# Mamba-2 mixer with a top-2 expert layer: expert rows loaded as exchanged 32x32 squares and turned by VectorE, landing waits moved to SyncE

## What was changed

A block's 128 rows are no longer loaded as they lie. Four blocks are loaded together by four DMAs, one for each group of 32 columns; each puts the 32x32 squares of the block where a turned block would have them, so that VectorE's transpose, which turns each 32x32 square by itself, ends with the whole block turned. TensorE's transpose, ScalarE's copy out of PSUM and their waits are gone. The weights and token numbers, two words of each row, are loaded into a table `meta` by two DMAs of their own, the first eight blocks' and the rest. SyncE now loads the counts, waits for the landings and raises `m_go`, on which GpSimd waits with a constant.

```diff
-        xin = [carve([ROW]) for _ in range(R8)]
+        xin = [carve([G4 * SUB, S32]) for _ in range(R8 // G4)]       # G4 = SUB = 4, S32 = 32
...
         SyncE
-            for w in range(R8):
-                load_block(0, w)
+            def load_meta(lo, hi, done):
+                sp.dma_start(meta[:, lo:hi, :], sorted_v[lo:hi].rearrange("n p r -> p n r")[:, :, D:ROW]).then_inc(done, 16)
+            def load_blocks(g, w):
+                if from_(g, 1):
+                    sp.wait_ge(m_xg, R8 * (g - 1) + G4 * (w + 1))
+                src = sorted_g[R8 // G4 * g + w]
+                for j in range(SUB):
+                    sp.dma_start(xin[w][S32 * j:S32 * j + S32],
+                                 src[:, S32 * j:S32 * j + S32].rearrange("(m r) c -> r m c", r=S32)).then_inc(m_in[w], 16)
+            load_blocks(0, 0)
+            load_meta(0, R8, m_first)
+            load_blocks(0, 1)
+            load_meta(R8, LIST, m_meta)
             write_rows(QUADS - 2)
             write_rows(QUADS - 1)
-            rolled(sp, BLOCKS, R8, 0, R8, load_block, done=R8)
+            def let_go(g, w):
+                j = R8 * g + w
+                if from_(j, 1):
+                    before_ = sp.value_load(put_wait[0:1, bass.ds(j, 1)], min_val=16, max_val=16 * (LIST // R8 + 1))
+                    if from_(j, 2):
+                        sp.wait_ge(m_out[(w - 2) % R8], 16 * (g + 2 if w >= 2 else g + 1))
+                    sp.wait_ge(m_out[(w - 1) % R8], before_)
+                sp.sem_inc(m_go, 1)
+            def moe(g, w):
+                j = R8 * g + w
+                let_go(g, w)
+                if w % G4 == 1 and before(j, LIST - R8):
+                    load_blocks(g + 1, w // G4)
+            sp.wait_ge(r_put, 1)
+            rolled(sp, BLOCKS, R8, R8, R8, moe)
...
         GpSimd, put(j)
-                if j >= 1:
-                    before_ = gp.value_load(put_wait[0:1, j:j + 1], min_val=16, max_val=16 * (LIST // R8 + 1))
-                    gp.wait_ge(m_out[(j - 2) % R8], landed(j - 2))
-                    gp.wait_ge(m_out[(j - 1) % R8], before_)
+                gp.wait_ge(m_go, j + 1)
                 gp.wait_ge(m_yo, j + 1)
-                gp.wait_ge(m_in[w], 16 * (g + 1))
...
         VectorE
+            def turn_rows(g, w):
+                j = R8 * g + w
+                ve_.wait_ge(m_in[w // G4], 16 * SUB * (g + 1))
+                if from_(j, 2):
+                    ve_.wait_ge(m_h2, j - 1)
+                k = SUB * (w % G4)
+                ve_.transpose(xg[w % 2], xin[w // G4][:, k:k + SUB, :].rearrange("p i c -> p (i c)")).then_inc(m_xg, 1)
...
             fetch(0, 1)
+            turn_rows(0, 0)
+            turn_rows(0, 1)
             gate(QUADS - 1, 1)
             activate(0, 1)
+            turn_rows(0, 2)
...
         TensorE
-                pe.transpose(bank[2][:, 0:P], xin[w][:, 0:D], ident[:, :]).then_inc(m_T, 1)
         ScalarE
-                act.activation(xg[v], bank[2][:, 0:P], ACT.Copy).then_inc(m_xg, 1)
```

More of the change, by code:

```diff
@@ L85, in build @@
     R8 = 8
+    S32 = 32
+    SUB = P // S32
+    G4 = 4
     FILL = 8
@@ L145, in build @@
         put_wait = sb("put_wait", [1, BLOCKS], I32)
+        meta = sb("meta", [P, LIST, 2])
         state = [[sb(f"state{b}{k}", [P, P]) for k in range(2)] for b in range(BATCH)]
@@ L281, in build @@
         c_in = sems("c_copied", 2)
-        m_in = sems("block_in", R8)
-        m_T, m_h1, m_h2, m_o = (sem(n) for n in ("rows_transposed", "h1_ready", "h2_ready", "expert_out_ready"))
+        m_in = sems("blocks_in", R8 // G4)
+        m_first, m_meta = sem("first_block_meta_in"), sem("block_meta_in")
+        m_h1, m_h2, m_o = (sem(n) for n in ("h1_ready", "h2_ready", "expert_out_ready"))
         m_w, m_w3, m_xg, m_s, m_a, m_yo = (sem(n) for n in ("w1_w2_copied", "w3_copied", "rowsT_ready", "silu_ready", "act_ready",
@@ L288, in build @@
         r_put = sem("put_waits_ready")
+        m_go = sem("expert_rows_may_go")
         block = ctx.enter_context(nc.Block())
@@ L300, in build @@
         sorted_v = sorted_rows.rearrange("(n p) r -> n p r", p=P)
+        sorted_g = sorted_rows.rearrange("(n p) r -> n p r", p=G4 * P)
         DECAYS = [(i, h) for i in range(QUADS) for h in range(HEADS)]
@@ L397, in _ @@
             sp.wait_ge(s_xs, CT * QUADS)
-            def load_block(g, w):
+            def load_meta(lo, hi, done):
+                sp.dma_start(meta[:, lo:hi, :], sorted_v[lo:hi].rearrange("n p r -> p n r")[:, :, D:ROW]).then_inc(done, 16)
+            def load_blocks(g, w):
                 if from_(g, 1):
-                    sp.wait_ge(m_out[w], 16 * (g + 1))
-                j = R8 * g + w
-                sp.dma_start(xin[w], sorted_v[j]).then_inc(m_in[w], 16)
-            for w in range(R8):
-                load_block(0, w)
+                    sp.wait_ge(m_xg, R8 * (g - 1) + G4 * (w + 1))
[7 more added lines that the diff above has]
+            load_meta(R8, LIST, m_meta)
             write_rows(QUADS - 2)
             write_rows(QUADS - 1)
-            rolled(sp, BLOCKS, R8, 0, R8, load_block, done=R8)
+            def let_go(g, w):
[13 more added lines that the diff above has]
+            rolled(sp, BLOCKS, R8, R8, R8, moe)
             results_out(sp)
@@ L510, in _ @@
             gp.wait_ge(b_out, 16 * BATCH * QUADS)
-            gp.wait_ge(r_put, 1)
             bound = gp.to_reg(N - 1)
@@ L518, in put @@
                 g, w = j // R8, j % R8
-                if j >= 1:
-                    before_ = gp.value_load(put_wait[0:1, j:j + 1], min_val=16, max_val=16 * (LIST // R8 + 1))
-                    gp.wait_ge(m_out[(j - 2) % R8], landed(j - 2))
-                    gp.wait_ge(m_out[(j - 1) % R8], before_)
+                gp.wait_ge(m_go, j + 1)
                 gp.wait_ge(m_yo, j + 1)
-                gp.wait_ge(m_in[w], 16 * (g + 1))
+                if j == 0:
+                    gp.wait_ge(m_first, 16)
+                elif j == R8:
+                    gp.wait_ge(m_meta, 16)
                 gp.indirect_dma_start(
-                    out=token_rows, out_offset=bass.IndirectOffsetOnAxis(ap=xin[w][:, D + 1:D + 2].bitcast(U32), axis=0),
+                    out=token_rows, out_offset=bass.IndirectOffsetOnAxis(ap=meta[:, j, 1:2].bitcast(U32), axis=0),
                     in_=yo[w], in_offset=None, bounds_check=bound, oob_is_err=False,
@@ L694, in _ @@
             rolled(act, QUADS + 1, 4, 1, 2, scan, done=1)
[L697 to L701, removed]
-                act.activation(xg[v], bank[2][:, 0:P], ACT.Copy).then_inc(m_xg, 1)
-            evac_rows(0, 0)
+            act.wait_ge(m_first, 16)
             def moe(g, w):
@@ L713, in moe @@
                     act.activation(s1[v], bank[v][:, 0:HP], ACT.Silu).then_inc(m_s, 1)
-                if before(j + 1, BLOCKS):
-                    evac_rows(j + 1, w + 1)
                 if from_(j, 1):
@@ L718, in moe @@
                     act.wait_ge(m_o, j)
+                    if fixed(j) and j == R8 + 1:
+                        act.wait_ge(m_meta, 16)
                     if from_(j, R8 + 1):
                         act.wait_ge(m_out[o], 16 * (g + 1 if w >= 1 else g))
-                    act.activation(yo[o], bank[3][:, 0:D], ACT.Copy, scale=xin[o][:, D:D + 1]).then_inc(m_yo, 1)
+                    act.activation(yo[o], bank[3][:, 0:D], ACT.Copy, scale=meta[:, bass.ds(j - 1, 1), 0]).then_inc(m_yo, 1)
             moe(0, 0)
@@ L1060, in moe @@
                     activate(g, w)
+                if before(j + 1, BLOCKS):
+                    turn_rows(g if w < R8 - 1 else g + 1, (w + 1) % R8)
                 if before(j, BLOCKS):
@@ L1229, in scan @@
                         pe.wait_ge(v_bw, q + 1)
-                    else:
-                        pe.wait_ge(m_xg, 3)
                     for m in range(Q):
@@ L1294, in _ @@
             pe.wait_ge(s_z, HEADS * QUADS)
-            turn_rows(0, 0)
             def hidden(to, x, weights):
@@ L1310, in moe @@
                     hidden(bank[v], xg[v], w12[v][:, 0]).then_inc(m_h1, 1)
-                    if before(j + 1, BLOCKS):
-                        turn_rows(g if w < R8 - 1 else g + 1, (w + 1) % R8)
                     if from_(j, 2):
```

## The program it belongs to

```python
# u: (2, 2048, 128), 8 experts, hidden size 341, two experts for each token
x  = u
xn = layernorm(x)
route = softmax over the top 2 of (xn @ gate_w.T), zero for the other experts
for each expert e:
    h = silu(xn @ w1[e].T) * (xn @ w2[e].T)
    moe += route[:, e] * (h @ w3[e].T)
out = x + mamba2(xn, ...) + moe          # mamba2: projections, conv, state scan, gate, norm, projection
```

## The kernel as it stood

| | before |
|---|---|
| median of three runs | 351.36 us |
| the profiled execution: its own time / its span | 352.26 us / 350.5 us |
| busy in the span: TensorE, VectorE, ScalarE, GpSimd | 306.2, 253.8, 182.0, 225.5 us |
| busy from 220 to 260 us: TensorE, VectorE, ScalarE, GpSimd | 39.41, 26.84, 18.89, 30.12 us |
| DMA share from 220 to 260 us, granted clock | 0.46, 1.00 |
| turned rows, TensorE (L1289) | 71 times, 282 ns each |
| block loads (L403), issue to landing | 71 times, 1.9 us |
| first block's transpose starts; last w3 product starts | 176.41 us; 339.34 us |

### One profiled run, no edit

One profiled execution on the slowest core, in us unless ns is written; L12 is line 12 of the kernel. 1 busy time (PEld: TensorE's weight loads), 2 busy tenths in 40 slices (PEclk: granted clock), 3 DMA queues, 4 the chain that ended last, 5 costly groups with the idle time before them and its releaser, 6 DMA issues. The chain is left out here.

```text
span 350.5 us, 8086 instructions
## 1 busy us (share of the span) xinstructions
PE 306.2 (87%) x2360; PEld 251.9 (72%) x2360; DVE 253.8 (72%) x588; ACT 182.0 (52%) x451; POOL 225.5 (64%) x204
## 2 busy tenths in 40 slices
PE   0686886989999999998979898999999999999970
PEld 0442322566776767866868898999999999999970
DVE  7918992499999999999774565766676666766630
ACT  2764578755857568575133444444444444444430
POOL 7760734760767677676701776768686868688684
PEclk9999899699999999999989999999999999999995
DMA  7999110421414235052231344434343444445340
GB/s 223 255 380 406 57 36 23 114 64 43 102 50 138 54 110 123 33 135 74 64 92 33 38 63 55 63 52 68 51 68 47 68 61 54 64 53 68 50 45 3
DMA packets 44646, 31.37 MB, mean 90 GB/s; under 512 B 6629, under 2 KB 41293, under 8 KB 44621
## 3 DMA queue, kind: packets, MB, share of 16 engines
q0 software_dynamic: 13568, 13.26, 20.4%
q1 hardware_dynamic: 28877, 16.77, 18.4%
q10 hardware_dynamic: 2176, 1.05, 1.1%
HBM read 13.59 MB, written 15.84 MB: 84 GB/s over the span
## 5 line engine op out<-in xcount | busy, mean ns | idle before, releaser
L525 POOL DMA_INDIRECT out<-work x71 | 116.1, 1636 | 41.5 <-issue 19.9
L1299 PE MATMUL bank<-work 128*128 128x128 f32 x852 | 117.1, 278 | 1.2 <-DVE work L923 0.8
L1299 PEld LDWEIGHTS bank<-work 128*128 128x128 f32 x852 | 108.2, 195 | 1.8 <-DVE work L923 1.0
L494 POOL DMA_INDIRECT sorted_rows<-rows,dest x64 | 68.9, 1076 | 24.0 <-issue 18.4
L1324 PE MATMUL bank<-xnT,work 128*128 128x128 f32 x426 | 59.3, 275 | 0.5 <-ACT work L721 0.5
L1053 DVE TENSOR_TENSOR work<-bank,work 128x384 f32<-128x384 f32 x71 | 39.5, 556 | 25.4 <-PE bank L1299 24.7
L721 ACT ACTIVATE work<-bank,work 128x128 f32<-128x128 f32 x71 | 26.1, 367 | 60.0 <-PE bank L1324 60.0
L1324 PEld LDWEIGHTS bank<-xnT,work 128*128 128x128 f32 x426 | 53.4, 192 | 0.7 <-issue 0.7
L803 DVE SCALAR_TENSOR_TENSOR work<-work,w_conv 128x512 f32<-128x512 f32 x72 | 52.4, 768 | 0.7
L1035 DVE COPY work<-w_exp 128x682 f32 x71 | 38.9, 548 | 15.5 <-issue 15.1
L713 ACT ACTIVATE work<-bank 128x384 f32<-128x384 f32 x71 | 34.8, 490 | 23.5 <-PE bank L1299 23.5
(11 more groups left out here) (156 smaller groups left out, 418.0 us busy)
## 6 DMA issues: line engine op xcount, KB each, us to landing
sorted_rows<-work POOLq DMA_DIRECT2D x9, 520.0 KB, 10.2
work<-sorted_rows SPq DMA_DIRECT2D x71, 65.0 KB, 1.9
work<-ecum_rows SPq DMA_DIRECT2D x16, 128.0 KB, 3.4
work<-work SPq DMA_DIRECT2D x16, 128.0 KB, 2.6
out<-acc SPq DMA_DIRECT2D x16, 128.0 KB, 2.7
w_exp<-in_w1T SPq DMA_DIRECT2D x1, 1364.0 KB
w_exp<-in_w2T SPq DMA_DIRECT2D x1, 1364.0 KB
out<-work POOLq DMA_INDIRECT x71, 3.3
```

The source lines that it names most:

```text
L494: gp.indirect_dma_start(out=sorted_rows, out_offset=bass.IndirectOffsetOnAxis(ap=dest[:, s, r:r + 1], axis=0), in_=rows[:, r, :], in_offse ...
L525: gp.indirect_dma_start(out=token_rows, out_offset=bass.IndirectOffsetOnAxis(ap=xin[w][:, D + 1:D + 2].bitcast(U32), axis=0), in_=yo[w], i ...
L1299: t = pe.matmul(to[:, P * k:P * k + P], weights[:, P * k:P * k + P], x, start=True, stop=True)
```

## Forecast, written ahead of the run

The prediction took GpSimd's puts in the expert stage, hardly TensorE, to set the end. Its terms -1 + 2.5 + 2 + 1, near +4.5 us, gave 355.5 us, with 349 to 362 us as the range.

## Measured

Slower: a run takes 2.3% more time than it did.

The changed kernel takes 359.59 us (median, 358.46 to 360.17) against 351.06 us for the kernel before, timed beside it: ratio 1.0228, 95% interval 1.0198 to 1.0258. It is slower by 2.3%. Medians are over all timed runs, while ratios leave out runs in the slower of two states that launches show, so the two need not agree to the last digit. The profiled execution spans 358.3 us, where it was 350.5.

The account below looks back on a forecast made before the run.

Parts of the forecast that it names:

- GpSimd's puts set the end, and not TensorE: Expert stage: 71 puts start over 150.6 us, 114.5 us of it their busy time and 36.1 us gaps.
- The 1.2 us that the forecast credited to a faster TensorE: Expert stage: puts waited some 1.2 us for TensorE and ScalarE, all a faster TensorE can give back; -1 in the sum.
- the value load was hidden and would bring nothing: Between puts on GpSimd: the count load already ran behind the running put; the gap of about 0.3 us stays.
- The strongest way to a faster time: Puts shorten from 1.636 to 1.56 us without count loads on GpSimd, saving 5 us: 348 us; chance of faster 0.26.
- only moves to SyncE and gains one more semaphore hop: Seven expert changes: the landing wait, near 2.3 us each and 14 us above the normal gap, is not saved.
- VectorE's wait for the squares ahead of the last quad's gate: Before the first put: waiting for four blocks' squares, 2,048 packets, delays the gate by 2 to 3 us; +2.5 in the sum.
- the table's 9,216 small packets: SyncE's queue ahead of the last writes of `out`: 11 to 20 us on 16 engines, delaying them; +2 in the sum.
- The price of a packet: DMA queue: about 36 ns per packet from the profile; 20 to 36 ns was used for the squares.
- smaller packets would lengthen landings: Every load: the squares quadruple its packets, which can lengthen landings, 1 us in all; +1 in the sum.

Follow-up runs that it names:

- all five kernels: The kernel before (351.06 us), the changed one (359.59 us), and three follow-ups: landing waits back on GpSimd (352.56), loads split two and two (350.54), no squares (349.03).
- the squares alone: The changed kernel with squares and VectorE's transposes kept, count loads and landing waits back on GpSimd: 352.56 us, ratio to the kernel before 1.0025.
- the waits alone: The kernel before, rows still loaded whole and turned by TensorE, with count loads and landing waits moved to SyncE: 349.03 us, ratio 0.9879.

## Review

### Why the prediction was right in its direction and wrong in its reason

The main cause: after the change SyncE does two jobs in one order. It waits for each landing and then releases the next put, and behind every fourth release it issues four loads back to back. With them and the load of the next count, the next release comes 2.6 to 3.1 us later. The puts follow each other every 1.86 us (1.56 busy, 0.30 between), so the release behind the loads comes too late: 10.35 us of gaps at every fourth put, more than the 7.8 us by which the span grew. Of these, 9.8 us lie at 12 puts whose awaited landing had come at least 0.77 us before their release. Issued two and two behind two releases, with everything else as in the change, the same loads gave 350.54 us beside 351.97 us for the kernel before; the change takes 359.59 us beside 351.06.

That GpSimd's puts set the end, and not TensorE. Right, and stronger than forecast: every result was ready at least 3.1 us before its put in the kernel before. With the squares kept and the landing waits back on GpSimd, TensorE's last product started 6.7 us earlier than before, and the time was 352.56 us against 351.97. The 1.2 us that the forecast credited to a faster TensorE were no waits for TensorE either; the releaser "ACT", which the timeline puts beside some puts, misleads there.

That the value load was hidden and would bring nothing. Right: the usual gap between two puts is 0.30 us in all five kernels, and the puts' busy time is 115.0 us with the squares alone (count loads on GpSimd) and 115.1 us with the waits alone (count loads on SyncE). The strongest way to a faster time, puts that shorten to 1.56 us without count loads, fails by the same two numbers. The puts do take 1.4 us less after the change, and about 1 us less with either half of it; what shortens them was not isolated.

That the landing wait "only moves to SyncE and gains one more semaphore hop". This step failed, twice and in opposite directions. The move shortens the gap at an expert change from 2.28 to 1.85 us, 3.1 us over seven (and to 1.76 us with the loads issued two and two, and 1.78 with the waits alone on SyncE). But the forecast asked only what the wait costs and not what else SyncE does between two releases. The loads and the releases share one queue; that product of the two halves of the change is where the time went. The Trainium skill, page "DMA: Bandwidth & Descriptors", section "Anatomy of one DMA — SWDGE (gpsimd) path", says that the DMA engines wait on no semaphore and that such a wait happens on the issuing sequencer before dispatch. The trace agrees for SyncE, where the four issues and the wait for the next landing stand one behind the other.

That VectorE's wait for the squares ahead of the last quad's gate would cost 2 to 3 us at the start. Right in kind, smaller in size: the gate slipped by 1.4 us and the first put by 1.7 us. VectorE waited 1.43 us for the squares and turned two blocks in 0.51 us, as the timeline of VectorE after the change shows:

```profile
178.39 0.51 DVE L1087 STREAM_TRANSPOSE work<-work 128x128 f32<-128x128 f32 x2 [1.43 <-DMA work<-sorted_rows]
178.82 1.36 DVE L948 SCALAR_TENSOR_TENSOR work<-work,d_skip,bank 128x512 f32<-128x512 f32 x2
...
191.36 1.12 DVE L977 SCALAR_TENSOR_TENSOR acc<-bank,work,acc 128x128 f32<-128x128 f32 x4
```

The gate ran from 178.82 instead of 177.46 us and the last addition from 191.36 instead of 189.72.

How much of that reaches the first put also hangs on TensorE's clock. With the squares kept and the landing waits back on GpSimd the gate ran as late, but the last addition started only 0.45 us late and the first put 0.5 us late, at 194.52. From 182 to 184 us the granted clock was 0.94 there and 0.50 after the change, and the same 24 products took 4.47 us instead of 5.49. Why the clock rose earlier in that one execution is not shown.

```profile
178.88 1.36 DVE L933 SCALAR_TENSOR_TENSOR work<-work,d_skip,bank 128x512 f32<-128x512 f32 x2
...
190.17 1.12 DVE L962 SCALAR_TENSOR_TENSOR acc<-bank,work,acc 128x128 f32<-128x128 f32 x4
```

```profile
179.02 4.47 PE L1311 MATMUL bank<-work 128*128 128x128 f32 x24 [4.04 <-DVE work L1072]
```

That the table's 9,216 small packets would hold up the last writes of `out`, 2 us in the sum. Wrong: from the end of the last addition to the first put are 3.3 us (192.48 to 195.75), where 3.2 us stood before (190.84 to 194.03). The price of a packet was mis-sized: 20 to 36 ns, of which 36 is the mean over packets of all sizes and 20 stands on no row. The packets of the table have 8 bytes and those of the squares 128; their records show 9.4 and 13.8 ns. So the table, issued at 178.68 us, was through 6.5 us later by the list of DMA issues, well ahead of the last addition at 191.36:

```profile
meta<-sorted_rows SPq DMA_DIRECT2D x1, 64.0 KB, 6.5
```

That smaller packets would lengthen landings, 1 us in all, which stood on no row. No: over the first 66 puts the mean time from start to landing is 3.41 us after and 3.38 before.

So the time fell inside the range (+4.5 us to 355.5 was forecast, in 349 to 362; +8.5 to 359.59 was measured), but by luck: the forecast lacked the main term, and some of what it did add was not there. What the span shows is +1.7 at the start, -1.4 in the puts, -3.1 at the expert changes and +10.5 in the other gaps, nearly all of it late releases.

### What to carry to other kernels

Before a wait is moved to an engine that seems free, list what that engine does between two such waits, and compare the longest stretch with the spacing that the receiver needs. Here a release came 2.6 to 3.1 us after the last with four load issues and a count load between them, where 1.86 us were needed, and 1.5 to 2.0 us with two issues. When an engine sets the pace, see first how long its inputs lie ready; here every result lay ready at least 3.1 us before its put, and 4.7 us on average, so that a faster engine in front had nothing to give. A mean price of a packet is no price for packets of another size: group the records by size first.

### What the runs showed of the hardware that was not expected

After the change a load issue on SyncE took 0.31 to 0.58 us (median 0.35) and the four of a burst about 1.93 us from first start to last end, so about 0.5 us each with what stands between them. The Trainium skill, page "DMA: Bandwidth & Descriptors", section "Issuing engines are not separate DMA queues", calls the sequencer's time to initiate a DMA usually small beside the DMA itself; here it was the issue time that set the end, as it held up the releases behind it.

The same wait for a landing, followed by the same put, costs 1.76 to 1.85 us of gap when SyncE waits and raises a semaphore for GpSimd, and 2.28 to 2.36 us when GpSimd waits itself, behind a wait whose count is in a register. What on GpSimd takes the 0.5 us more was not isolated.

VectorE turned a whole 128x128 block of 32-bit values in 302 ns, once the load had exchanged the 32x32 squares; the load then moves each row as four packets of 128 bytes, 4 x 13.8 = 55 ns, where one of 520 bytes took 32 ns.

After the change TensorE stood idle for 4.17 us ahead of the first block, where it had waited 1.05 us for the rows and 0.37 us for their copy. Its granted clock was then 0.50, the lower of its two levels (1.2 GHz), from 178 to 184 us. In the kernel before it was at that level from 180 to 182 us, with 0.85 and 0.79 in the 2 us on either side:

```profile
178.96 5.49 PE L1326 MATMUL bank<-work 128*128 128x128 f32 x24 [4.17 <-DVE work L1087]
```
